# Two of three bias additions moved from GpSimd into a PSUM product on TensorE, in a two-layer cross-attention kernel

## The diff under test

The biases `bo` and `bf1` are no longer added to x by GpSimd. Each is split during setup into three bf16 parts that sit in rows 0, 64 and 96 of `added`. For each tile of the output projection and of the last layer, TensorE adds one bf16 product to the accumulation in PSUM: `pick` (zero but for rows 0, 64 and 96, which hold the inverse of the factor that the drain applies) times `added`. VectorE's waits for these two biases go, and the biases stay in GpSimd's list for `bf0` alone. The loads of `bo` and `bf1` move from slot (1, 0) to the end of the first loads. The fills, units and layernorm lists keep their slots.

```diff
-BIAS = {9: [(3, 0), (1, 0)], 15: [(1, 2)], 16: [(2, 2)], 17: [(3, 2), (2, 0)]}
+BIAS = {9: [(1, 0)], 15: [(1, 2)]}
...
+            def load_added():
+                for n, name in enumerate(("bo", "bf1")):
+                    sp.dma_start(unsplit[:, n, :], a[name].partition_broadcast(P)).then_inc(added_in, 16)
...
+            def added_row(n):
+                v, o = unsplit[:, n, :], added[:, n, :]
+                pool.wait_ge(added_in, 16 * 2)
+                pool.tensor_scalar(o, v, 1.0, None, ALU.mult).then_inc(row_step, 1)
+                pool.wait_ge(row_step, 4 * n + 1)
+                pool.tensor_tensor(v[64:128, :], v[64:128, :], o[64:128, :], ALU.subtract).then_inc(row_step, 1)
...
+                pool.tensor_scalar(o[96:128, :], v[96:128, :], 1.0, None, ALU.mult).then_inc(row_made, 1)
+                pool.wait_ge(row_made, n + 1)
...
-                bias = {1: "bf0", 2: "bo", 3: "bf1"}[j]
                 if b == 0:
-                    pool.wait_ge(bias_in, 16 if j == 1 else 48)
+                    pool.wait_ge(bias_in, 16)
                 for t in (pair, pair + 1):
-                    ins = pool.tensor_tensor(xs(b)[:, t, :], xs(b)[:, t, :], k[bias][:, :], ALU.add)
+                    ins = pool.tensor_tensor(xs(b)[:, t, :], xs(b)[:, t, :], k["bf0"][:, :], ALU.add)
...
                 elif (stage, what) == ("Z", "out"):
-                    dve.wait_ge(biased, BIASED[2, n - n % 2, b] + 1)
                     add_to(use, f[:, F_OUT:F_OUT + 1])
...
-                    dve.wait_ge(biased, BIASED[3, n - n % 2, b] + 1)
                     add_to(use, f[:, F_M:F_M + 1])
...
                 for j in range(ND1):
-                    ins = products(pe, o, lambda h: qc[:, h, j, t * P:(t + 1) * P], lambda h: k["wo"][:, h, j, :],
-                                   j == 0, j == ND1 - 1)
-                ins.then_inc(bank_full, 1)
+                    products(pe, o, lambda h: qc[:, h, j, t * P:(t + 1) * P], lambda h: k["wo"][:, h, j, :], j == 0, False)
+                pe.matmul(o, pick[:, 0, :], added[:, 0, :], start=False, stop=True).then_inc(bank_full, 1)
...
                 for c in range(ND):
-                    ins = products(pe, o, lambda h: xT4[:, t, h, c, :], lambda h: k["m"][:, h, c, :],
-                                   c == 0, c == ND - 1)
-                ins.then_inc(bank_full, 1)
+                    products(pe, o, lambda h: xT4[:, t, h, c, :], lambda h: k["m"][:, h, c, :], c == 0, False)
+                pe.matmul(o, pick[:, 1, :], added[:, 1, :], start=False, stop=True).then_inc(bank_full, 1)
```

More of the change, by code:

```diff
@@ L33 @@
 BIG = -1e30
[L36 to L44, removed]
 NS = 18
@@ L66 @@
          [("X", "f", 2), ("X", "f", 3)]]
-UNITS = [("X", 0), ("X", 1), ("X", 2), ("X", 3), ("X", 4), ("X", 5), ("X", 6), ("X", 7), None, None, ("Y", 0), ("Y", 1), ("Y", 2), ("Y", 3), ("Y", 4), ("Y", 5), ("Y", 6), ("Y", 7)]
-def lag(stage, what, n):
-    if stage == "Y":
-        return {"q": 1, "pv": 1 if n < 4 else 2}[what]
-    return {"W": -1, "X": 0, "Z": 3 if what == "f" else 2}[stage]
-def there(b):
-    return 0 <= b < B
-FIRST, LAST = -1, B + 2
-SLOTS = [(i, s) for i in range(FIRST, LAST + 1) for s in range(NS)] + [(LAST + 1, s) for s in range(3)]
-def fills_of(i, s):
-    if i in OWN:
-        return OWN_FILLS.get((i, s), [])
-    return [u + (i - lag(*u),) for u in FILLS[s] if there(i - lag(*u))]
-def unit_of(i, s):
-    if i in OWN:
-        return OWN_UNITS.get((i, s))
-    return UNITS[s] and UNITS[s] + (i if UNITS[s][0] == "X" else i - 1,)
+UNITS = [("X", 0),
+         ("X", 1),
+         ("X", 2),
+         ("X", 3),
+         ("X", 4),
+         ("X", 5),
+         ("X", 6),
+         ("X", 7),
+         None,
+         None,
+         ("Y", 0),
+         ("Y", 1),
+         ("Y", 2),
+         ("Y", 3),
+         ("Y", 4),
+         ("Y", 5),
+         ("Y", 6),
+         ("Y", 7)]
 OWN = (-1, 0, 1, 7, 8, 9, 10, 11)
-OWN_FILLS = {(-1, 0): [("S", "s", 2, 0)],
[1 row of a table removed]
+OWN_FILLS = {(-1, 0): [("S", "s", 2, 0)], (-1, 1): [("S", "k0", 0, 0), ("S", "k0", 1, 0), ("S", "k0", 2, 0), ("S", "k0", 3, 0)],
              (-1, 2): [("S", "k0", 4, 0), ("S", "s", 3, 0)], (-1, 4): [("S", "k0", 5, 0)], (-1, 5): [("S", "k0", 6, 0)],
@@ L167 @@
              (8, 6): [(3, 2, 6)], (8, 12): [(3, 0, 6)], (9, 15): [(3, 0, 7)], (10, 2): [(3, 2, 7)]}
-OWN_BIAS = {(0, 10): [(1, 0, 0)], (0, 13): [(1, 2, 0)], (1, 3): [(2, 0, 0)], (1, 9): [(1, 0, 1)], (1, 15): [(1, 2, 1)],
[3 rows of a table removed]
+OWN_BIAS = {(0, 10): [(1, 0, 0)], (0, 13): [(1, 2, 0)], (1, 9): [(1, 0, 1)], (1, 15): [(1, 2, 1)], (7, 9): [(1, 0, 7)],
+            (7, 17): [(1, 2, 7)]}
+APPLY = {6: [(2, 2)], 7: [(1, 0)], 9: [(3, 0)], 10: [(0, 0)], 11: [(0, 2)], 13: [(1, 2)], 15: [(3, 2)], 17: [(2, 0)]}
+LOWER = {6: [(2, 2)], 7: [(1, 0)], 9: [(3, 0)], 10: [(0, 0)], 11: [(0, 2)], 13: [(1, 2)], 16: [(3, 2)], 17: [(2, 0)]}
@@ new lines @@
+BIAS = {9: [(1, 0)], 15: [(1, 2)]}
+LN0_STATS = 8
+HEADWISE = {("X", 0), ("X", 2), ("X", 4), ("X", 6), ("X", 7), ("Y", 1), ("Y", 3), ("Y", 4), ("Y", 6)}
+ROWS_BY_DVE = set()
+ROWS_BY_POOL = {(2, 0), (2, 2), (3, 0), (3, 2)}
+LOW_BY_POOL = {("X", 1), ("X", 4), ("X", 5), ("X", 6), ("X", 7), ("Y", 0), ("Y", 1)}
+SPLIT = {"X": 2, "Y": 2}
+LOWEST = {"X": 2, "Y": 2}
+TURN = {"X": 2, "Y": 2}
+WHEN = {"DVE with bias WV0": (-1, 0), "DVE maximum WV0": (-1, 0), "DVE split low WK0": (-1, 0), "ACT ln apply first 0": (-1, 1),
+        "ACT split high WV0": (-1, 1), "POOL bias WV0 vb0": (-1, 2), "DVE rows low first 0": (-1, 2), "DVE with bias WQ0": (-1, 2),
+        "DVE maximum WF 0": (-1, 2), "POOL rstd of 0 0 NT 0": (-1, 2), "DVE split low WV0": (-1, 2), "DVE maximum WF 1": (-1, 3),
+        "SP load WK1 0": (-1, 5), "POOL first rows first 0": (-1, 5), "DVE rows low first 1": (-1, 7),
+        "DVE joined maximum WF": (-1, 7), "ACT split high WQ0": (-1, 7), "DVE ternary": (-1, 7), "SP turn first rows": (-1, 8),
+        "POOL first rows first 1": (-1, 8), "ACT ln apply first 1": (-1, 8), "DVE maximum WK1 0": (-1, 10),
+        "SP load WK1 1": (-1, 11), "DVE split low WQ0": (-1, 11), "DVE mask rows": (-1, 11), "DVE factor PV0": (-1, 13),
+        "DVE small factors": (-1, 14), "ACT split high WF 0": (-1, 15), "SP load k 0 0": (-1, 15), "SP keep mask": (-1, 15),
+        "DVE maximum WK1 1": (-1, 17), "DVE with bias WK1": (-1, 17), "ACT split high WF 1": (-1, 17),
+        "DVE spectrum factor": (-1, 17), "DVE split low WF 0": (-1, 17), "DVE split low WF 1": (-1, 17), "SP load v 0 0": (-1, 17),
+        "DVE pads": (-1, 17), "SP load table 2 nsin in": (0, 0), "ACT split high WK1 0": (0, 2), "DVE split low WK1 0": (0, 4),
[3 rows of a table added]
+        "ACT split high WV1 0": (0, 17), "ACT split high WV1 1": (0, 17), "DVE split low WV1 0": (0, 17),
+        "DVE split low WV1 1": (0, 17), "SP load WQ1 0": (1, 0), "SP load WQ1 1": (1, 0), "DVE maximum WQ1 0": (1, 0),
+        "DVE maximum WQ1 1": (1, 1), "DVE with bias WQ1": (1, 3), "SP load WO 0": (1, 6), "SP load x 2": (1, 6),
+        "SP load WO 1": (1, 7), "ACT split high WQ1 0": (1, 7), "ACT split high WQ1 1": (1, 7), "DVE split low WQ1 0": (1, 7),
+        "DVE factor N1": (1, 8), "DVE factor E1": (1, 8), "DVE split low WQ1 1": (1, 8), "SP load k 1 0": (1, 8),
+        "SP load k 0 2": (1, 8), "DVE joined maximum WO": (1, 10), "DVE maximum WO 1": (1, 10), "DVE maximum WO 0": (1, 10),
+        "DVE clear values": (1, 10), "DVE clear keys": (1, 10), "ACT split high WO 0": (1, 12), "SP load v 1 0": (1, 14),
+        "SP load v 0 2": (2, 0), "ACT split high WO 1": (2, 1), "DVE factor OUT": (2, 2), "DVE split low WO 0": (2, 2),
[3 rows of a table added]
+        "POOL added row 0": (-1, 10), "POOL added row 1": (-1, 12)}
@@ new lines, with __init__, next, lag @@
+EACH = {"store": 4, "load k1": 4, "load v1": 4, "load x": 5, "load k0": 8, "load v0": 13}
+class Count:
+    def __init__(self):
+        self.base, self.local = 0, 0
+    def next(self):
+        self.local += 1
+        return self.base + self.local
+def lag(stage, what, n):
+    if stage == "Y":
+        return {"q": 1, "pv": 1 if n < 4 else 2}[what]
+    return {"W": -1, "X": 0, "Z": 3 if what == "f" else 2}[stage]
+def there(b):
+    return 0 <= b < B
+FIRST, LAST = -1, B + 2
+SLOTS = [(i, s) for i in range(FIRST, LAST + 1) for s in range(NS)] + [(LAST + 1, s) for s in range(3)]
@@ L172, with fills_of, unit_of @@
+def fills_of(i, s):
+    if i in OWN:
+        return OWN_FILLS.get((i, s), [])
+    return [u + (i - lag(*u),) for u in FILLS[s] if there(i - lag(*u))]
+def unit_of(i, s):
+    if i in OWN:
+        return OWN_UNITS.get((i, s))
+    return UNITS[s] and UNITS[s] + (i if UNITS[s][0] == "X" else i - 1,)
 SLOT_FILLS = [fills_of(*g) for g in SLOTS]
@@ L308 @@
 M_SHIFT = 1.0 / 512.0
-F_E0, F_E1, F_PV0, F_OUT, F_WSC, F_M, F_BV0, F_BV1, F_N0, F_N1 = range(10)
+F_E0, F_E1, F_PV0, F_OUT, F_WSC, F_M, F_BV0, F_BV1, F_N0, F_N1, F_IOUT, F_IM = range(12)
 def split_count(name, parts=None):
@@ L365, in layers @@
```

(280 more changed lines are left out.)

7 lines of the change are left out of this document (removed), and 22 rows, old and new, of tables (OWN_BIAS, OWN_FILLS, WHEN).

## The computation

```
x = x + attention0(layernorm(x), ctx, mask)     # 16 heads of 32, no output projection
x = x + (quantise(layernorm(x)) @ ternary.T) * scale + bf0
h = attention1(layernorm(x), ctx)               # 16 heads of 64
x = x + h @ Wo + bo                             # "output projection"
x = x + real(ifft(fft(layernorm(x)) @ Wfreq)) + bf1   # "last layer", folded to one matrix M
```

## The kernel as it stood

| | whole span | 350 to 460 us |
|---|---|---|
| TensorE busy | 897.2 us (86%) | 103.0 of 110 us |
| VectorE busy | 835.0 us (80%) | 92.1 us |
| ScalarE busy | 648.9 us (63%) | 78.9 us |
| GpSimd busy | 579.0 us (56%) | 74.1 us |

### One profiled run, no edit

One profiled execution on the slowest core, in us unless ns is written; L12 is line 12 of the kernel. 1 busy time (PEld: TensorE's weight loads), 2 busy tenths in 40 slices (PEclk: granted clock), 3 DMA queues, 4 the chain that ended last, 5 costly groups with the idle time before them and its releaser, 6 DMA issues.

```text
span 1037.5 us, 17964 instructions
## 1 busy us (share of the span) xinstructions
PE 897.2 (86%) x6236; PEld 495.0 (48%) x6236; DVE 835.0 (80%) x1451; ACT 648.9 (63%) x1808; POOL 579.0 (56%) x588
## 2 busy tenths in 40 slices
PE   0799798978679988998899899989999998799587
PEld 0447574544335544554445445545554454444343
DVE  7997869799887898789978997899788968845724
ACT  2538853676865696669666966796578746525710
POOL 3306664543654678467747774776478636715513
PEclk9999999988889999999999999999999999899989
DMA  8871669594757566847593858485857554622605
GB/s 290 144 174 29 129 137 158 159 226 94 139 85 150 83 127 109 196 74 134 104 201 68 151 99 194 80 146 100 186 95 132 106 132 82 123 41 65 115 8 162
DMA packets 352904, 130.39 MB, mean 126 GB/s; under 512 B 333487, under 2 KB 342640, under 8 KB 349999
## 3 DMA queue, kind: packets, MB, share of 16 engines
q1 hardware_dynamic: 352815, 129.25, 61.0%
HBM read 33.57 MB, written 15.96 MB: 48 GB/s over the span
## 4 chain that ended last, share of the span: by engine, by line
PE 36%; DVE 27%; ACT 11%; POOL 10%; DMA 7%; issue 6%; SPq 3%; ACTq 0%; DVEq 0%; POOLq 0%
PE wb L264 10%; PE wb L265 10%; PE wb L266 10%; ACT pr L1039 5%; DMA prT<-ph 4%; POOL pr L885 3%; DVE xh L1320 3%; PE wb L1581 3%; DVE ph L1402 3%; DVE parts L1117 2%; ACT xh L1064 2%; DVE mx L1382 2%; DVE xr L1336 2%; POOL xr L911 2%; POOL xn L900 2%
## 5 line engine op out<-in xcount | busy, mean ns | idle before, releaser
L885 POOL TENSOR_TENSOR pr<-pr,sm 128x616 f32<-128x616 f32 x128 | 177.8, 1389 | 225.9 <-DVE sm L1397 225.9
L1039 ACT ACTIVATE pr<-scores,bound,factor 128x77 f32<-128x77 f32 x576 | 230.5, 420 | 8.5 <-POOL ph L890 2.1
L264 PE MATMUL wb<-xT,wq_hl 128*128 128x512 f16 (+1 forms) x400 | 151.5, 379 | 15.5 <-DMA xT<-xh 8.2
L265 PE MATMUL wb<-xT,wq_hl 128*128 128x512 f16 (+1 forms) x400 | 151.4, 378 | 0.0
L266 PE MATMUL wb<-xT,wq_hl 128*128 128x512 f16 (+1 forms) x400 | 151.2, 378 | 0.0
L1052 ACT ACTIVATE ph<-pr 128x618 f16<-128x618 f32 x128 | 93.5, 731 | 46.6 <-POOL pr L885 33.2
L1039 ACT ACTIVATION_READ_ACCUMULATOR pr<-scores,bound,factor 128x1 f32 x576 | 119.5, 207 | 0.0
L264 PE MATMUL wb<-wo_hl,qc 128*128 128x512 f16 x276 | 105.6, 383 | 5.5 <-DVE x L1336 3.2
L266 PE MATMUL wb<-wo_hl,qc 128*128 128x512 f16 x276 | 105.6, 383 | 0.0
L265 PE MATMUL wb<-wo_hl,qc 128*128 128x512 f16 x276 | 105.6, 383 | 0.0
L1320 DVE TENSOR_TENSOR xh<-xn,xh 128x1024 f16<-128x1024 f32 x48 | 76.9, 1601 | 22.7 <-ACT xn L1067 9.4
(11 more groups left out here) (232 smaller groups left out, 2443.0 us busy)
## 6 DMA issues: line engine op xcount, KB each, us to landing
xr<-in_x SPq DMA_DIRECT2D x6, 1024.0 KB, 5.9
out_x<-xr SPq DMA_DIRECT2D x5, 1024.0 KB, 5.1
xr<-in_wk SPq DMA_DIRECT2D x3, 1024.0 KB, 6.9
xr<-in_wq SPq DMA_DIRECT2D x3, 1024.0 KB, 10.2
xr<-in_wv SPq DMA_DIRECT2D x3, 1024.0 KB, 5.7
k1b<-scr_k SPq DMA_DIRECT2D x16, 154.0 KB, 4.3
scr_k<-k1b SPq DMA_DIRECT2D x7, 308.0 KB, 5.9
x<-in_x SPq DMA_DIRECT2D x2, 1024.0 KB, 7.3
```

Of the source, the lines that this page charges most:

```text
L264: pe.matmul(out, lhs(0), rhs(0), start=start, stop=False, **kw)
L265: pe.matmul(out, lhs(0), rhs(1), start=False, stop=False, **kw)
L885: pool.tensor_tensor(v, v, s, ALU.mult).then_inc(probs_ready, 1)
L1039: ins = act.activation(pr[U % 3][:, h // 4, cols], sc[:, U % 2, h // 4, cols], ACT.Exp, bias=bound[:, U % 2, h:h + 1], scale=k["factor"][: ...
```

## Expected

No engine alone was taken to set the loop's length, TensorE being nearest to a bound (busy 103.0 of 110 us). 1041.4 - 8 (GpSimd's relief) + 5 (products) gave about 1038 us, range 1025 to 1050.

## On the chip

The edit hardly moved the run time (+0.48%).

The changed kernel takes 1042.73 us (median of 19 runs, 1039.92 to 1046.56), the kernel before 1037.09 us over 19 runs; its first three runs, the 1041.44 us above, lie at the upper end of its range. The ratio is 1.0048, 95% interval 1.0036 to 1.0059: about 5 us slower (0.0048 of 1038 us).

The account below looks back on a forecast made before the run.

Parts of the forecast that it names:

- GpSimd's relief counted as 8 us: Loop, 350 to 900 us: 64 fewer GpSimd additions save 6 us, plus 2 us from the batches on either side.
- their 3.3% share of the chain: GpSimd's bias addition into xr, 18 us of 550 us; two thirds, 12 us, can go, of which half is counted.
- The products counted as 5 us: 64 added products take 14 us of TensorE time; TensorE lines are about a third of the chain, so some 5 us.
- The setup, 0 to 2 us: Setup: two added broadcasts and ten GpSimd operations come behind the loads it waits for, costing 0 to 2 us.
- The strongest way to the other side: TensorE, 94% busy, has no room: nearly all 14 us lengthens the run, GpSimd gives back 5; 1050 us; slower 0.33.

## Looking back

### Why the prediction was wrong

The prediction was 1038 us, a small gain of some 3 us; the change lost about 5 us, 1042.73 against 1037.09. The 1041.4 us that the prediction started from lay 4 us above the later median of the kernel before, so its time came out closer than its change did: the change was missed by some 8 us, the size of the overlap told below.

**Main cause.** With 64 additions gone from GpSimd, time added to TensorE lengthens the loop in full, and each of the 64 added products costs its whole TensorE time: with the products taken out of the changed kernel it took 0.9907 of the time before, with them 1.0048, a price of 14.6 us (11.7 to 17.5) for 64 x 0.216 = 13.8 us of TensorE time. A batch took 98.84 us without and 100.56 us with eight products. The relief of GpSimd had brought the batch down from 100.50 to 98.8 us; the products took all of it back, and the setup came on top.

- *GpSimd's relief counted as 8 us.* Right in mechanism and a little small: the kernel before without the 64 additions took 1028.08 us, 10.7 us less. That additions queue ahead of normalising was read rightly from their 3.3% share of the chain: without two of them the second of two normalisings followed 2.86 instead of 5.17 us behind the first, and of the 128 normalisings 111 instead of 97 found GpSimd idle and waiting for their sums. How much of the 10.7 us comes by this queue is not shown; the same run also left out VectorE's waits for the additions, and some of VectorE's instructions became shorter.
- *The products counted as 5 us, because TensorE's lines are a third of the chain.* This is the step that failed. The third was the share in a kernel still held up by GpSimd, and there it serves: added to the kernel before, with the additions left in place, the products cost 6.1 us (3.9 to 8.3). But the change takes the additions out first. In the kernel without them the three lines have 15.5 to 15.6% each of the chain where they had 9.1 to 9.3% before, and the price is 14.6 us. Nor does the new share give that price: in the changed kernel without its products TensorE has 49% of the chain over the whole span, 36% in the kernel before, and 49% of 13.8 us is under 7 us. Why the products cost all of their time there is not shown beyond the measured price. The two terms, relief and products, were read from one trace and added; they aren't independent. Gains and losses of the separate runs add up to -10.7 + 6.1 + about 2 for the setup, a gain of 2.6 us; the kernel with all of it loses 5. The nearly 8 us between are the overlap: once TensorE's products are in, removing the additions is worth only some 3 us (1.0059 with products and additions, 1.0030 with products alone and no split in the setup; the two intervals just overlap).
- *The setup, 0 to 2 us, and left out of the sum.* In size right, at the upper end, as far as the times tell: with GpSimd's ten splitting operations replaced by two that clear the tile, the kernel took 1.0030 of the time before, 1.9 us less than the change, with intervals that overlap. It was not a matter of what the operations come behind, as the prediction argued, but of what runs beside them: four int32 instructions of VectorE took 3.75 instead of 1.80 us, and the first normalising started at 85.54 instead of 82.89 us.
- *The strongest way to the other side* named the mechanism that came true, TensorE with no room, nearly all of the 14 us lengthening the run. It gave GpSimd's relief 5 us and came to 1050; the relief was 10.7, and the result lies within the range of 1025 to 1050 us, on the other side of no change. The prediction gave slower a chance of 0.33, against 0.51 for faster.

TensorE's busy share doesn't tell this: in the stretch from 350 to 460 us it was 103.0 of 110 us before and 103.9 after. What shows that something has moved is the chain: its three costliest TensorE lines went from 9.1 to 9.3% each to 16.6 to 17.0%, while the period stayed at 100.5 to 100.6 us. The removal did that by itself, as the changed kernel without its products has 16.8 to 16.9%. Nor was it the clock: from 465 to 867 us the granted clock was 1.00, the higher level of 2.4 GHz, on average in the kernel before, in the changed one, and in those without products or additions.

On the size of a product, the Trainium skill ("TensorE: Matmul & The Clock Gate", section "Back-to-back issue gap") gives 512 columns an isolated spacing of columns / 2.4 + 2.5 ns at the full clock, about 216 ns. The trace agrees with that figure: one of the new products and its neighbours start at 399.67, 399.88 and 400.10 us, at a granted clock of 1.00 in this stretch. For a sustained stream of weight loads and products the same section has about 131 ns; the products here, each with a weight load, stood 0.216 us apart, and the measurement decides.

That the place doesn't matter was tried: with 64 products of zero at the ends of the second layer's query tiles in place of those of the output projection and last layer, the kernel took 1.0045 of the time before (1.0020 to 1.0070), and with the products in their old place it took 1.0030 (1.0013 to 1.0047), the split of the biases left out of the setup in both. Had the place been the cause, the time would have fallen by some 5 us.

### What to carry to other kernels

A share of the chain prices, at best, a small change to the kernel that was traced, not a second change on top of the first: price the added work in the kernel that the removal leaves behind. When work moves off an engine that holds up a loop onto one that is nearly as busy, count the whole duration on the receiving engine as a possible cost. How busy that engine is doesn't decide it: TensorE was busy 93 to 94% of the loop (372.6 of 402 us before, 376.9 without the additions), and the same 64 products cost 6.1 us in the one kernel and 14.6 us in the other. A run with the removal alone and one with the addition alone, set beside the change, show that the two do not add.

### What was not expected of the hardware

Some of VectorE's operations were slower beside GpSimd's on SBUF: four int32 shifts of 128x512 took 3.75 us with GpSimd splitting the biases and 1.80 us without, and the subtraction of two SBUF operands (128x1024) 2.18 us instead of 1.23. A reduction of 128x2048 beside the same work was not: 2.28 us from 41.04 us with the split, 2.28 us from 41.31 us without. The Trainium skill ("SBUF — State Buffer", section "Who interferes with whom") says that VectorE's instructions in a two-port mode, and those with two SBUF inputs where GpSimd reads SBUF, contend with GpSimd for a shared pair of ports, which one of them holds for a whole instruction. These rows agree that such instructions are slowed; who holds the ports, and for how long, they do not show.

The loop is in line with it. The mean of that subtraction over 48 instructions is 1601 ns in the kernel before and 1419 ns in it without the 64 additions, so part of the 10.7 us of relief may be VectorE's; how much was not measured.
